# Transposing the hidden activations of a mixture of experts as rounded high and low parts

## The chip, the cores and the metric

The kernel runs on one core of one Trainium2 chip. The metric is the device time of one execution in microseconds (us), as the median of several runs.

## What is computed

The reference is a block of three layers with residual sums, over 8 sequences of 256 tokens of 256 features, 2048 tokens in all: half a feed-forward layer, an attention layer (a gated delta rule with six heads), and the same feed-forward layer again. The change touches the feed-forward layer alone, which runs twice:

```
scores = jax.nn.sigmoid(xt @ gate_w.T)
top_scores, top_idx = jax.lax.top_k(scores, TOP_K)      # 2 of 8 experts
...
h = jnp.einsum('td,edh->eth', xt, w1)
u = jnp.einsum('td,edh->eth', xt, w3)
y = jnp.einsum('eth,ehd->etd', jax.nn.silu(h) * u, w2)
routed = jnp.einsum('etd,te->td', y, combine)
shared = jax.nn.silu(xt @ sw1) * (xt @ sw3) @ sw2
return (routed + shared).reshape(b, s, d)
```

The hidden width is 176. The matrix products use fp32r, a rounded f32. To keep f32 accuracy each operand is split into a rounded high part and a low part (the rest), and a product is made of three matmuls: high by low, low by high, high by high (`acc3`, lines 341 to 343).

## The kernel before

All is written out by hand: each engine has its own instruction stream, and semaphores (`wait_ge`, `then_inc`) order them. Within an engine, instructions run in the order in which the code has them.

A feed-forward stage (`f` = 0 and 1) works through 62 jobs in the order of the list `JOBS`: 12 shared jobs (a tile of 128 tokens by the shared expert), 46 expert jobs (a tile of 128 sorted tokens by one of 8 experts, 23 tiles for each of two groups of tokens), and 4 more shared jobs. Every engine has a loop over `q`, the job, in `feed_forward`, and takes part in several jobs in one iteration:

- TensorE: `up(q)` makes h and u of job q, 6 matmuls of 352 columns; `turn_in(q + 2)`, for expert jobs, transposes the input tile `xin` (2 transposes with 128 weight columns, line 555); `turn_hidden(q - 1)` transposes the hidden activations `a` [128 tokens, 176] in two halves of 88 (line 589); `down(q - 2)` makes the output with 6 matmuls of 256 columns, with `ah` and `al` [88, 2, 128] as weights.
- ScalarE: `silu(q)` (line 896), `high_in(q + 2)` (`xh`, line 903), `high_hidden(q - 1)` (rounds the transposed activations out of PSUM into `ah`, line 910) and `result(q - 2)` (`ysb`, line 919).
- VectorE: `product(q)` (`a` = silu times u, line 1371), `low_in(q + 2)` (`xl`, line 1379), `low_hidden(q - 1)` (`al` = PSUM minus `ah`, line 1386), `add_shared(q - 2)`. In iteration 2 it also runs `route(f, 1)`, a chain of some thirty small instructions that picks the experts of group 1. In its middle the route waits for TensorE's `positions(f, 1)`, which stands ahead of `up(4)` (`POS1 = 4`) and itself waits for the first part of the route (`chosen_ok`). Late in the loop `combine(n)` adds the two expert results of the tokens of group 0.
- SyncE: `sorted_tiles(f)` issues the loads of `xin` (a ring of 4, line 398) and the stores of `ysb` (line 404) from one queue. In step i it issues load i and then store i − 6, and a store waits for its result.
- GpSimd: `gather(f, 0)` and `gather(f, 1)` fetch the results for the tokens, 16 indirect DMAs each (line 1146); each waits until all stores of its group's tiles have landed.

Most buffers (`a`, `ah`, `al`, the PSUM banks) are used in turn, two of each.

Of the kernel before, what the change touches and what calls it, by code (L numbers as in the profile page):

```python
# [5 lines left out]
ALU = mybir.AluOpType  # L6
ACT = mybir.ActivationFunctionType
AX_X = mybir.AxisListType.X
F32 = mybir.dt.float32
F32R = mybir.dt.float32r  # L10
# [3 lines left out]
P = 128  # L14
B, T, D = 8, 256, 256
# [50 lines left out]
LAST = [EXJ[g * GX + GX - 1] for g in range(NG)]  # L66
POS1 = 4
PAIRS = E // 2
# [55 lines left out]
def macaron(nc, x, wq, wk, wv, wg, wa, wb, wo, cwq, cwk, cwv, a_log, dt_bias, nw, gate_w,  # L124
# [47 lines left out]
    gl = at("gl", o + 8 * KD * E, [P, KD, E], F32R)  # L172
    o += 12 * KD * E
    XN = (o + 63) // 64 * 64
    xn = at("xn", XN, [P, NT, D])
# [14 lines left out]
    for f in range(2):  # L190
# [8 lines left out]
        for name, shape, dt in (("xin", [P, XR, D], F32), ("xh", [P, XS, KD, P], F32R), ("xl", [P, XS, KD, P], F32R),  # L199
                                ("sil", [P, 2, HID], F32), ("a", [P, 2, HID], F32),  # L200
                                ("ah", [HH, 2, 2, P], F32R), ("al", [HH, 2, 2, P], F32R),
                                ("ysb", [P, YR, D], F32), ("yg", [P, GR, D], F32),
# [70 lines left out]
    small = {}  # L273
    for n in ["z", "az", "ez", "w", "lnw", "isone", "sp", "g", "eb", "beta", "bG", "orms", "ostd"]:
        small[n] = at("sm_" + n, o, [P, NT, H])
        o += 4 * NT * H
    ge = at("ge", o, [P, 3, INST])
    o += 12 * INST
# [40 lines left out]

        "t1_ok xh_ok xl_ok up_ok silu_ok a_ok t2_ok ah_ok al_ok dn_ok y_ok sh_ok cmb_ok moe_ok "  # L320

# [179 lines left out]
    def _(pe):  # L501
# [43 lines left out]
        def feed_forward(f):  # L545
# [38 lines left out]
            def turn_hidden(q):  # L584
                pe.wait_ge(s["a_ok"], NJ * f + q + 1)
                if q >= 2:
                    pe.wait_ge(s["al_ok"], NJ * f + q - 1)
                for k in range(2):
                    mm = pe.transpose(ps[0:HH, 4 + q % 2, k * P:(k + 1) * P], t["a"][:, q % 2, k * HH:(k + 1) * HH],  # L589
                                      ident[:, C_ID:C_ID + P])  # L590
                mm.then_inc(s["t2_ok"], 1)

            def down(q):
                kind, i = JOBS[q]
                if q == 0:
                    pe.wait_ge(s["wlo_sh"], 2 * f + 2)
                if q in FIRST[:1]:
                    pe.wait_ge(s["wlo_p"], LOWS * f + LOWS)
                    pe.wait_ge(s["wlo_v"], LOWV * f + LOWV)
                pe.wait_ge(s["al_ok"], NJ * f + q + 1)  # L600
                if q >= 2:
                    pe.wait_ge(*evicted(f, q - 2))
                dst = ps[:, 6 + q % 2, 0:D]
                for k in range(2):
                    if kind == "sh":
                        wh, wl = t["w2h"][:, E, k, :], t["w2l"][:, E, k, :]
                    else:
                        e = bass.ds(expert[i], 1)
                        wh = t["w2h"][:, e, k, :].rearrange("p o c -> p (o c)")
                        wl = t["w2l"][:, e, k, :].rearrange("p o c -> p (o c)")  # L610
                    mm = acc3(pe, dst, t["ah"][:, q % 2, k, :], t["al"][:, q % 2, k, :], wh, wl, k == 0, k == 1)
                mm.then_inc(s["dn_ok"], 1)

            for q in range(NJ + 2):
                if q == POS1:
# [10 lines left out]
                if q + 2 < NJ and JOBS[q + 2][0] == "ex":  # L626
                    turn_in(q + 2)
                if 1 <= q <= NJ:
                    turn_hidden(q - 1)
                if q >= 2:  # L630
                    down(q - 2)

# [202 lines left out]
    def _(act):  # L835
# [53 lines left out]
        def feed_forward(f):  # L889
# [15 lines left out]

            def high_hidden(q):
                act.wait_ge(s["t2_ok"], NJ * f + q + 1)
                if q >= 2:
# [11 lines left out]

            for q in range(NJ + 2):
                if q < NJ:
# [3 lines left out]
                if 1 <= q <= NJ:  # L926
                    high_hidden(q - 1)
                if q >= 2 and JOBS[q - 2][0] == "ex":
                    result(q - 2)

# [138 lines left out]
        act.wait_ge(s["rgate"], 32)  # L1069
        act.copy(gh[:, :, :], gr[:, :, :]).then_inc(s["wgt_hi"], 1)  # L1070
        layernorm(0, 0)
        high_shared_up(0)
# [180 lines left out]
    def _(v):  # L1253
# [110 lines left out]
        def feed_forward(f):  # L1364
            t = ffn[f]

            def product(q):
                v.wait_ge(s["silu_ok"], NJ * f + q + 1)
                if q >= 2:
                    v.wait_ge(s["t2_ok"], NJ * f + q - 1)  # L1370
                v.tensor_tensor(t["a"][:, q % 2, :], t["sil"][:, q % 2, :], ps[:, q % 2, HID:UP],  # L1371
# [9 lines left out]

            def low_hidden(q):
                v.wait_ge(s["ah_ok"], NJ * f + q + 1)
                if q >= 2:
                    v.wait_ge(s["dn_ok"], NJ * f + q - 1)
                v.tensor_tensor(t["al"][:, q % 2, :, :], ps[0:HH, 4 + q % 2, 0:D].rearrange("p (k t) -> p k t", k=2),  # L1386
                                t["ah"][:, q % 2, :, :].bitcast(F32), ALU.subtract).then_inc(s["al_ok"], 1)

# [22 lines left out]

            for q in range(NJ + 2):
                if q < NJ:
# [3 lines left out]
                if 1 <= q <= NJ:  # L1417
                    low_hidden(q - 1)
                if q >= 2 and JOBS[q - 2][0] == "sh":
                    add_shared(q - 2)  # L1420
                if q == 2:
                    route(f, 1)
# [303 lines left out]
```

## Time and profile before

| | us |
|---|---|
| median of 3 runs | 782.52 (780.47 to 784.75) |
| the profiled execution | 780.83 |
| its span, first to last instruction | 778.8 |
| TensorE busy in the span | 511.0 (66%) |
| VectorE busy | 491.4 (63%) |
| ScalarE busy | 285.4 (37%) |
| GpSimd busy | 265.3 (34%) |

The first feed-forward stage takes the span from about 58 to 224 us, the second from about 613 us to the end. The attention layer lies between. The mean granted TensorE clock over the span was 0.829 of full speed. Busy shares are means over stages with different limits, so the rows below are taken by stretch. The profiler lists weight loads (PEld) apart from matmuls (PE), since they overlap; the start of one matmul to the start of the next is what a matmul costs in a row of them.

### The profile page before, as it was taken

The numbers are of one execution on the slowest core, as the hardware profiler recorded it, in microseconds if no ns is written. First come the engines' busy times: TensorE is split into PE (matmuls) and PEld (weight loads), VectorE is DVE, ScalarE is ACT, GpSimd is POOL, SyncE is SP. The second block draws the span as 40 slices with busy tenths as digits, with TensorE's granted clock in tenths as the row PEclk, the third lists the DMA queues.
The fourth block names the chain that finished last, engine by engine and source line by source line (L and its number), as shares of the span: only waits on it lengthen the run. The fifth ranks groups of instructions, "written<-read, shape, count | busy, mean of one in ns | idle before, by whom it ended". The sixth has DMA issues, their size and how long they took to land.

```text
span 778.8 us, 18636 instructions
## 1 busy us (share of the span) xinstructions
PE 511.0 (66%) x7110; PEld 476.9 (61%) x7110; DVE 491.4 (63%) x988; ACT 285.4 (37%) x680; POOL 265.3 (34%) x233
## 2 busy tenths in 40 slices
PE   2555799999607997563000577768363979999980
PEld 1455799999605886353000567667352979999970
DVE  3556554467555868999796157767757365445653
ACT  3424255555225788501000021212522214555530
POOL 1565610051361000796996000000434552005225
PEclk9997899999856999777555599999655679999995
DMA  9982234364220000005101750000300323436544
GB/s 267 285 282 75 89 105 128 116 198 149 82 61 0 1 1 0 1 3 91 73 0 71 119 146 4 5 5 15 73 2 27 103 73 110 124 115 196 165 119 138
DMA packets 80924, 70.41 MB, mean 90 GB/s; under 512 B 33896, under 2 KB 75336, under 8 KB 80584
## 3 DMA queue, kind: packets, MB, share of 16 engines
q1 hardware_dynamic: 73416, 51.40, 23.8%
q0 software_dynamic: 6144, 16.79, 6.9%
q8 instruction: 60, 0.98, 0.5%
q10 hardware_dynamic: 1280, 1.05, 0.5%
q14 instruction: 24, 0.20, 0.1%
HBM read 37.49 MB, written 31.72 MB: 89 GB/s over the span
## 4 chain that ended last, share of the span: by engine, by line
PE 53%; DVE 19%; POOL 10%; issue 7%; DMA 4%; ACT 4%; SPq 2%; ACTq 0%; DVEq 0%; POOLq 0%
PE ps L341 12%; PE ps L342 11%; PE ps L343 11%; PE ps L589 3%; POOL yg L1146 3%; POOL U L1218 3%; POOL tmpP L1212 3%; PE ps L555 3%; DVE ysum L1435 3%; PE ps L512 3%; DVE y L1451 2%; PE ps L774 2%; PE ps L748 2%; PE ps L754 2%; DVE vareps L1274 2%
## 5 line engine op out<-in xcount | busy, mean ns | idle before, releaser
L1146 POOL DMA_INDIRECT yg<-sorted_y,posi x64 | 61.1, 954 | 187.6 <-DMA sorted_y<-ysb 156.3
L1371 DVE TENSOR_TENSOR a<-sil,ps 128x176 f32<-128x176 f32 x124 | 41.6, 336 | 123.3 <-ACT sil L896 123.3
L1133 POOL DMA_INDIRECT sorted_x<-xn,posi x64 | 70.5, 1102 | 66.3 <-DVE posi L1357 48.0
L341 PE MATMUL ps<-w2h,al 88*128 (+1 forms) x248 | 81.5, 329 | 0.0
L896 ACT ACTIVATE sil<-ps 128x176 f32<-128x176 f32 x124 | 39.3, 317 | 106.7 <-PE ps L343 106.7
L512 PE MATMUL ps<-ident,xn 128*128 128x128 f32 x96 | 23.8, 430 | 76.4 <-DVE xn L1286 76.4
L342 PE MATMUL ps<-w2l,ah 88*128 (+1 forms) x248 | 70.9, 286 | 0.0
L343 PE MATMUL ps<-w2h,ah 88*128 (+1 forms) x248 | 70.5, 284 | 0.0
L512 PEld LDWEIGHTS ps<-ident,xn 128*128 128x128 f32 x96 | 17.2, 216 | 81.7 <-DVE xn L1286 63.7
L774 PE MATMUL ps<-R,tt 32*32 32x64 f32 x768 | 14.7, 227 | 74.2 <-DMA tt<-inv_in 71.3
L341 PE MATMUL ps<-w13h,xl 128*128 x184 | 59.8, 325 | 2.3 <-issue 2.3
L343 PE MATMUL ps<-w13h,xh 128*128 x184 | 59.5, 323 | 0.0
L774 PEld LDWEIGHTS ps<-R,tt 32*32 32x32 f32 x768 | 12.7, 113 | 76.1 <-DMA tt<-inv_in 71.5
L342 PE MATMUL ps<-w13l,xh 128*128 x184 | 59.3, 322 | 0.0
L589 PE MATMUL ps<-ident,a 128*88 128x128 f32 x248 | 49.1, 281 | 13.3 <-DVE a L1371 13.3
L1386 DVE TENSOR_TENSOR al<-ps,ah 88x256 fp32r<-88x256 f32 x124 | 51.1, 412 | 2.4 <-ACT ah L910 1.8
L910 ACT CAST ah<-ps 88x256 fp32r<-88x256 f32 x124 | 46.1, 372 | 13.0 <-PE ps L589 12.6
L341 PEld LDWEIGHTS ps<-w2h,al 88*128 88x128 f32 x248 | 48.2, 194 | 1.1 <-DVE al L1386 0.8
L342 PEld LDWEIGHTS ps<-w2l,ah 88*128 88x128 f32 x248 | 48.3, 195 | 0.0
L343 PEld LDWEIGHTS ps<-w2h,ah 88*128 88x128 f32 x248 | 47.8, 193 | 0.0
L1108 POOL MEMSET ones_b<- 128x128 bf16 x2 | 0.4, 204 | 133.9 <-DVE xres L1639 131.9
L919 ACT COPY ysb<-ps 128x256 f32<-128x256 f32 x92 | 34.3, 373 | 26.9 <-PE ps L343 26.9
(209 smaller groups left out, 1588.6 us busy)
## 6 DMA issues: line engine op xcount, KB each, us to landing
xin<-sorted_x SPq DMA_DIRECT2D x92, 128.0 KB, 2.2
sorted_y<-ysb SPq DMA_DIRECT2D x92, 128.0 KB, 1.7
sorted_x<-zero SPq DMA_DIRECT2D x8, 736.0 KB, 10.5
r<-in_L_ffn_w_dram SPq DMA_DIRECT2D x32, 176.0 KB, 4.7
r<-in_L_ffn_w_dram SPq DMA_DIRECT2D x4, 704.0 KB
xres<-_attn_hidden_states_dram SPq DMA_DIRECT2D x8, 256.0 KB, 8.5
X<-tri_out SPq DMA_DIRECT2D x1, 1536.0 KB, 6.4
inv_in<-U SPq DMA_DIRECT2D x1, 1536.0 KB, 5.1
```

Of the source, the lines that this page charges most:

```text
L341: pe.matmul(dst, ll, rh, start=start, stop=False, **kw)
L342: pe.matmul(dst, lh, rl, start=False, stop=False, **kw)
L343: return pe.matmul(dst, lh, rh, start=False, stop=stop, **kw)
L512: mm = pe.transpose(ps[:, m % 4, k * 2 * P + (n % 2) * P:k * 2 * P + (n % 2) * P + P], xn[:, src, k * P:(k + 1) * P], ident[:, C_ID:C_ID + P])
L589: mm = pe.transpose(ps[0:HH, 4 + q % 2, k * P:(k + 1) * P], t["a"][:, q % 2, k * HH:(k + 1) * HH], ident[:, C_ID:C_ID + P])
L774: mm = pe.matmul(ps[r, 2 + g, v], tt[r, (g * NC + c) * H + h, :], R[r, g, v], start=True, stop=True)
L896: act.activation(t["sil"][:, q % 2, :], ps[:, q % 2, 0:HID], ACT.Silu).then_inc(s["silu_ok"], 1)
L910: act.copy(t["ah"][:, q % 2, :, :], ps[0:HH, 4 + q % 2, 0:D].rearrange("p (k t) -> p k t", k=2)).then_inc(s["ah_ok"], 1)
L1133: pool.indirect_dma_start(sorted_x[g][:, :], bass.IndirectOffsetOnAxis(ap=ffn[f]["posi"][:, g, n * TOP + k:n * TOP + k + 1], axis=0), xn[: ...
L1146: pool.indirect_dma_start(t["yg"][:, slot % GR, :], None, sorted_y[g][:, :], bass.IndirectOffsetOnAxis(ap=ffn[f]["posi"][:, g, n * TOP + k ...
L1371: v.tensor_tensor(t["a"][:, q % 2, :], t["sil"][:, q % 2, :], ps[:, q % 2, HID:UP], ALU.mult).then_inc(s["a_ok"], 1)
L1386: v.tensor_tensor(t["al"][:, q % 2, :, :], ps[0:HH, 4 + q % 2, 0:D].rearrange("p (k t) -> p k t", k=2), t["ah"][:, q % 2, :, :].bitcast(F3 ...
```

## The change

The high and low parts of the hidden activations are now made before the transposition, in token order, by two new buffers `th` and `tl` [128, 2, 176]. ScalarE rounds `a` into `th`; VectorE subtracts into `tl`. TensorE transposes both with ordinary fp32r matmuls against a rounded identity `ident_r`: 4 matmuls a job (high and low, two halves each) in place of 2 transposes. The results then go from PSUM to `ah` by a ScalarE copy as before and to `al` by a VectorE copy. Both parts fill one PSUM bank.

The pipeline is one iteration longer: the hidden transposition in iteration q belongs to job q − 2 and the down product to job q − 3. `positions(f, 1)` moves ahead of `up(2)`, and `route(f, 1)` into iteration 1. `ident_r` is made once by ScalarE at the start. To make room, three small tiles of the attention layer take the places of tiles that are dead by then.

```
-POS1 = 4
+POS1 = 2
...
+    ident_r = at("ident_r", o, [P, P], F32R)
+    o += 4 * P
...
+                                ("th", [P, 2, HID], F32R), ("tl", [P, 2, HID], F32R),
...
-    for n in ["z", "az", "ez", "w", "lnw", "isone", "sp", "g", "eb", "beta", "bG", "orms", "ostd"]:
+    for n in ["z", "az", "ez", "w", "lnw", "isone", "sp", "g", "eb", "beta"]:
...
+    for n, dead in (("bG", 5), ("orms", 3), ("ostd", 2)):
+        small[n] = at("sm_" + n, o - 4 * NT * H * dead, [P, NT, H])
...
 TensorE:
             def turn_hidden(q):
-                pe.wait_ge(s["a_ok"], NJ * f + q + 1)
+                if q == 0:
+                    pe.wait_ge(s["idr_ok"], 1)
+                pe.wait_ge(s["tl_ok"], NJ * f + q + 1)
                 if q >= 2:
+                    pe.wait_ge(s["ah_ok"], NJ * f + q - 1)
                     pe.wait_ge(s["al_ok"], NJ * f + q - 1)
-                for k in range(2):
-                    mm = pe.transpose(ps[0:HH, 4 + q % 2, k * P:(k + 1) * P], t["a"][:, q % 2, k * HH:(k + 1) * HH],
-                                      ident[:, C_ID:C_ID + P])
+                for i, part in enumerate(("th", "tl")):
+                    for k in range(2):
+                        mm = pe.matmul(ps[0:HH, 4 + q % 2, (2 * i + k) * P:(2 * i + k + 1) * P],
+                                       t[part][:, q % 2, k * HH:(k + 1) * HH], ident_r[:, :], start=True, stop=True)
                 mm.then_inc(s["t2_ok"], 1)
...
+                pe.wait_ge(s["ah_ok"], NJ * f + q + 1)
                 pe.wait_ge(s["al_ok"], NJ * f + q + 1)
...
-            for q in range(NJ + 2):
+            for q in range(NJ + 3):
...
-                if 1 <= q <= NJ:
-                    turn_hidden(q - 1)
-                if q >= 2:
-                    down(q - 2)
+                if 2 <= q <= NJ + 1:
+                    turn_hidden(q - 2)
+                if q >= 3:
+                    down(q - 3)
...
 ScalarE:
             def high_hidden(q):
+                act.wait_ge(s["a_ok"], NJ * f + q + 1)
+                if q >= 2:
+                    act.wait_ge(s["t2_ok"], NJ * f + q - 1)
+                act.copy(t["th"][:, q % 2, :], t["a"][:, q % 2, :]).then_inc(s["th_ok"], 1)
+
+            def high_turned(q):
                 act.wait_ge(s["t2_ok"], NJ * f + q + 1)
...
                 if 1 <= q <= NJ:
                     high_hidden(q - 1)
-                if q >= 2 and JOBS[q - 2][0] == "ex":
-                    result(q - 2)
+                if 2 <= q <= NJ + 1:
+                    high_turned(q - 2)
+                if q >= 3 and JOBS[q - 3][0] == "ex":
+                    result(q - 3)
...
+        act.wait_ge(s["const_in"], 16)
+        act.copy(ident_r[:, :], ident[:, C_ID:C_ID + P]).then_inc(s["idr_ok"], 1)
...
 VectorE:
             def product(q):
                 v.wait_ge(s["silu_ok"], NJ * f + q + 1)
                 if q >= 2:
-                    v.wait_ge(s["t2_ok"], NJ * f + q - 1)
+                    v.wait_ge(s["th_ok"], NJ * f + q - 1)
+                    v.wait_ge(s["tl_ok"], NJ * f + q - 1)
...
             def low_hidden(q):
+                v.wait_ge(s["th_ok"], NJ * f + q + 1)
+                if q >= 2:
+                    v.wait_ge(s["t2_ok"], NJ * f + q - 1)
+                v.tensor_tensor(t["tl"][:, q % 2, :], t["a"][:, q % 2, :], t["th"][:, q % 2, :].bitcast(F32),
+                                ALU.subtract).then_inc(s["tl_ok"], 1)
+
+            def low_turned(q):
...
-                v.tensor_tensor(t["al"][:, q % 2, :, :], ps[0:HH, 4 + q % 2, 0:D].rearrange("p (k t) -> p k t", k=2),
-                                t["ah"][:, q % 2, :, :].bitcast(F32), ALU.subtract).then_inc(s["al_ok"], 1)
+                v.tensor_copy(t["al"][:, q % 2, :, :],
+                              ps[0:HH, 4 + q % 2, D:2 * D].rearrange("p (k t) -> p k t", k=2)).then_inc(s["al_ok"], 1)
...
-                if q == 2:
+                if q == 1:
                     route(f, 1)
```

How this stands in the instruction streams: first TensorE in an expert job, from the last up matmul to the first down matmuls. Names are the tiles; a number behind a name tells buffers of the same name apart. Before:

```order
L343 MATMUL ps<-w13h_70,xh_78 128x352
L555 MATMUL ps<-ident,xin_76 128x128 x2
L589 MATMUL ps<-ident,a_81 88x128 x2
L341 ISA
L341 MATMUL ps<-w2h_72,al_83 128x256
L342 REGISTER_ALU
L342 MATMUL ps<-w2l_73,ah_82 128x256
```

After:

```order
L348 MATMUL ps<-w13h_71,xh_79 128x352
L560 MATMUL ps<-ident,xin_77 128x128 x2
L598 MATMUL ps<-ident_r,th_83 88x128 x2
L598 MATMUL ps<-ident_r,tl_84 88x128 x2
L346 ISA
L346 MATMUL ps<-w2h_73,al_86 128x256
L347 REGISTER_ALU
```

The one row of two transposes has become two rows of two matmuls, and the down product behind them belongs to a job one iteration older.

Then TensorE at the start of the first stage, ahead of `positions(0, 1)` (L536 before, L541 after). Before:

```order
L343 MATMUL ps<-w13h_70,xhi 128x352
L589 MATMUL ps<-ident,a_81 88x128 x2
L341 MATMUL ps<-w2h_72,al_83 128x256
L342 MATMUL ps<-w2l_73,ah_82 128x256
L343 MATMUL ps<-w2h_72,ah_82 128x256
L341 MATMUL ps<-w2h_72,al_83 128x256
L342 MATMUL ps<-w2l_73,ah_82 128x256
L343 MATMUL ps<-w2h_72,ah_82 128x256
L536 MATMUL ps<-chosen_106,before_b_107 128x72
```

After:

```order
L346 MATMUL ps<-w13h_71,xlo 128x352
L347 MATMUL ps<-w13l_72,xhi 128x352
L348 MATMUL ps<-w13h_71,xhi 128x352
L346 MATMUL ps<-w13h_71,xlo 128x352
L347 MATMUL ps<-w13l_72,xhi 128x352
L348 MATMUL ps<-w13h_71,xhi 128x352
L541 MATMUL ps<-chosen_109,before_b_110 128x72
L545 MATMUL ps<-chosen_109,ones_b_111 128x64
```

Before, four up products, three hidden transpositions and two down products stand ahead of it; after, two up products.

Last VectorE at the same place. Before, from the first two products to the route's first two instructions (L1322, L1324):

```order
L1371 TENSOR_TENSOR a_81<-sil_80,ps 128x176 [waits silu_ok] x2
L1386 TENSOR_TENSOR al_83<-ps,ah_82 88x256 [waits ah_ok]
L1371 TENSOR_TENSOR a_81<-sil_80,ps 128x176 [waits t2_ok,silu_ok]
L1386 TENSOR_TENSOR al_83<-ps,ah_82 88x256 [waits ah_ok]
L1392 SCALAR_TENSOR_TENSOR xres<-ps,xres 128x256 [waits dn_ok]
L1322 TENSOR_TENSOR gt_86<-sc_87 128x512 [waits sig_ok]
L1324 TENSOR_TENSOR gt_86<-gt_86,ident 128x512 [waits dch]
```

After, to the route's choice of experts, `chosen` (the route begins at L1342):

```order
L1392 TENSOR_TENSOR a_82<-sil_81,ps 128x176 [waits silu_ok] x2
L1407 TENSOR_TENSOR tl_84<-a_82,th_83 128x176 [waits th_ok]
L1342 TENSOR_TENSOR gt_89<-sc_90 128x512 [waits sig_ok]
L1344 TENSOR_TENSOR gt_89<-gt_89,ident 128x512 [waits dch]
L1346 TENSOR_REDUCE rank_91<-gt_89 128x64 [waits dch]
L1347 TENSOR_REDUCE less_92<-gt_89 128x64
L1348 TENSOR_TENSOR rank_91<-rank_91,less_92 128x64 [waits dch]
L1349 TENSOR_TENSOR chosen_109<-rank_91,ident 128x64 [waits dch]
```

The third product, both low parts out of PSUM and the first shared result have moved behind the route; one subtraction in token order (`tl`) stands ahead of it.

## Rows read from the trace of the kernel before

**Rows 1.** Busy time by stretch: us, then PE, PEld, DVE, ACT, POOL busy (instructions), clock.

```profile
120.00:126.00 6.00, 6.00 (x48) 5.93 (x46) 2.87 (x9) 3.35 (x12) 0.00 (x0) 1.00 0.39 115
174.00:180.00 6.00, 6.00 (x47) 5.94 (x46) 4.87 (x14) 3.45 (x12) 2.19 (x3) 1.00 0.64 196
```

**Rows 2.** Timeline of an expert job: start us, us, engine, line, operation, idle before.

```profile
120.40 0.32 PE L341 MATMUL ps<-w13h,xl 128*128 x1
...
121.36 0.43 SPq L398 DMA_DIRECT2D xin<-sorted_x  x1
121.37 0.38 PE L555 MATMUL ps<-ident,xin 128*128 128x128 f32 x2
...
122.52 0.33 PE L341 MATMUL ps<-w13h,xl 128*128 x1
...
123.12 0.32 SPq L404 DMA_DIRECT2D sorted_y<-ysb  x1
...
123.48 0.43 SPq L398 DMA_DIRECT2D xin<-sorted_x  x1
```

**Rows 3.** Timeline of two shared jobs, TensorE's hidden transposition.

```profile
202.30 0.38 PE L589 MATMUL ps<-ident,a 128*88 128x128 f32 x2
...
204.19 0.38 PE L589 MATMUL ps<-ident,a 128*88 128x128 f32 x2
```

**Rows 4.** Timeline, TensorE, gate scores at clock 1.00 and at 0.50.

```profile
53.89 0.25 PE L341 MATMUL ps<-gh,xlo 128*128 128x8 f32 x1
54.00 0.25 PE L342 MATMUL ps<-gl,xhi 128*128 128x8 f32 x1
...
603.64 0.35 PE L342 MATMUL ps<-gl,xhi 128*128 128x8 f32 x1
603.86 0.35 PE L343 MATMUL ps<-gh,xhi 128*128 128x8 f32 x1
```

**Rows 5.** Groups by shape: line, engine, shapes, count, busy us, mean ns, idle before.

```profile
L1386 DVE TENSOR_TENSOR al<-ps,ah 88x256 fp32r<-88x256 f32 x124 | 51.1, 412 | 2.4 <-ACT ah L910 1.8
...
L1371 DVE TENSOR_TENSOR a<-sil,ps 128x176 f32<-128x176 f32 x124 | 41.6, 336 | 123.3 <-ACT sil L896 123.3
L896 ACT ACTIVATE sil<-ps 128x176 f32<-128x176 f32 x124 | 39.3, 317 | 106.7 <-PE ps L343 106.7
...
L341 PEld LDWEIGHTS ps<-w13h,xl 128*128 128x128 f32 x184 | 34.6, 188 | 2.7 <-issue 2.7
...
L589 PEld LDWEIGHTS ps<-ident,a 128*88 128x88 f32 x248 | 29.3, 125 | 15.7 <-DVE a L1371 14.4
L555 PEld LDWEIGHTS ps<-ident,xin 128*128 128x128 f32 x184 | 25.7, 140 | 2.0
```

**Rows 6.** Line 704, plain f32, six matmuls in the code: ns min/median/max.

```profile
L704 PE MATMUL ps<-rhsd,ident x12: 592/592/1222, 317.7 to 324.1; 128*128 128x512 f32 x12
```

**Rows 7.** DMA issues, median us to landing: stretches from 100, 150, 160, 700 us.

```profile
xin<-sorted_x SPq DMA_DIRECT2D x21, 128.0 KB, 2.2
...
xin<-sorted_x SPq DMA_DIRECT2D x5, 128.0 KB, 3.0
...
xin<-sorted_x SPq DMA_DIRECT2D x12, 128.0 KB, 2.5
...
xin<-sorted_x SPq DMA_DIRECT2D x17, 128.0 KB, 2.3
```

**Rows 8.** Timeline, TensorE around the route of group 1, both stages.

```profile
76.18 0.21 PE L536 MATMUL ps<-chosen,before_b 128*128 128x72 bf16 x1 [2.17 <-DVE chosen L1329]
...
81.42 0.65 PE L589 MATMUL ps<-ident,a 128*88 128x128 f32 x2 [3.77 <-DVE a L1371]
...
623.98 0.21 PE L536 MATMUL ps<-chosen,before_b 128*128 128x72 bf16 x1 [2.15 <-DVE chosen L1329]
...
629.22 0.65 PE L589 MATMUL ps<-ident,a 128*88 128x128 f32 x2 [3.32 <-DVE a L1371]
```

**Rows 9.** Timeline, GpSimd, first gather of group 1.

```profile
204.33 0.95 POOL L1146 DMA_INDIRECT yg<-sorted_y,posi  x1 [21.58 <-DMA sorted_y<-ysb]
```

More of the change, by code:

```diff
@@ L318, in macaron @@
         "sc_ok sig_ok chosen_ok pos_ok posi_ok owner_ok disp0 disp1 "
-        "t1_ok xh_ok xl_ok up_ok silu_ok a_ok t2_ok ah_ok al_ok dn_ok y_ok sh_ok cmb_ok moe_ok "
+        "t1_ok xh_ok xl_ok up_ok silu_ok a_ok idr_ok th_ok tl_ok t2_ok ah_ok al_ok dn_ok y_ok sh_ok cmb_ok moe_ok "
         "cbz pj_ok pj_ev tap_ok conv_ok tq_ok tq_ev dch "
@@ L919, in result @@
                 act.copy(t["ysb"][:, i % YR, :], ps[:, 6 + q % 2, 0:D]).then_inc(s["y_ok"], 1)
-            for q in range(NJ + 2):
+            for q in range(NJ + 3):
                 if q < NJ:
@@ L1410, in combine @@
                         e.then_inc(s["st_ok"], 1)
-            for q in range(NJ + 2):
+            for q in range(NJ + 3):
                 if q < NJ:
@@ L1418, in feed_forward @@
                     low_hidden(q - 1)
-                if q >= 2 and JOBS[q - 2][0] == "sh":
-                    add_shared(q - 2)
-                if q == 2:
+                if 2 <= q <= NJ + 1:
+                    low_turned(q - 2)
+                if q >= 3 and JOBS[q - 3][0] == "sh":
+                    add_shared(q - 3)
+                if q == 1:
                     route(f, 1)
```

## The prediction, made before the changed kernel was run

> **What bounds the kernel now.** I read the busy shares by stretch first, then the engine timelines inside one expert job and one shared job, then the landing times of the DMAs, and last the chain that ended last. In the steady part of both feed-forward stages TensorE never rests: in the stretch from 120 us it is busy 6.00 of 6.00 us at granted clock 1.00, VectorE 2.87, ScalarE 3.35; while the gather of group 0 runs, VectorE rises to 4.87 [rows 1]. So the period of a job is TensorE's own work. An expert job's first up matmul starts at 120.40 and the next one's at 122.52: 2.12 us [rows 2]. A shared job, which has no transposition of its input, takes 204.19 − 202.30 = 1.89 us [rows 3]. The difference, 0.23 us for two f32 transposes with 128 moving columns, gives 0.115 us for one. A job's hidden transposition (2 of them) thus costs 0.23 us, and there are 124 jobs. Of these, 118 (59 in each stage: 12 shared, 46 expert and the one that runs beside the last expert result) lie ahead of the moment that starts the end of the stage: the gather of group 1 on GpSimd, which sat 21.58 us waiting for the last store of an expert tile [rows 9]. What the four last shared jobs do after that is covered by 16 gathers.
>
> **TensorE's part.** Removed: 2 f32 transposes per job, 0.23 us. Added: 4 fp32r matmuls with 88 weight columns and 128 moving columns. The trace has none of this size, so they are bounded by neighbours. Nearest from one side: the gate scores, fp32r with 128 weight columns and only 8 moving ones, start 0.11 us apart at full clock (53.89, 54.00), 0.22 at half (603.64, 603.86) [rows 4]. With 8 columns to stream, this spacing must be the weight load. The loads themselves say the same: an fp32r load of 128 columns shows 188 ns, an f32 transposing one 140 ns for 128 and 125 ns for 88 columns [rows 5], so fp32r loads cost more and loads get cheaper with fewer columns. If the load goes with the columns, a new matmul costs 0.11 × 88/128 = 0.076 us, four 0.305: +0.075 us per job. Streaming is below that: an expert job's twelve large matmuls stream 6 × 352 + 6 × 256 = 3648 columns in 2.12 − 4 × 0.115 = 1.66 us, so 128 columns take 0.058. If the load is paid as for 128 columns, four cost 0.44: +0.21. If an fp32r matmul under 256 columns is worked as plain f32 is, the price goes to 0.21 each (twice the gate's spacing, as the plain f32 matmul's records are two per matmul, 592 ns each [rows 6]): four 0.85, +0.62. If the load hides wholly, four cost 0.23: +0.0. I take +0.075, since two rows (125 against 140 ns) show that a load shortens with its columns, and the gate's 8-column record lasts 0.25 us, which is what one pass behind a load would leave. Sum: 118 × 0.075 = 8.9 us; ends 0 and 73.5.
>
> The Trainium skill ("TensorE: Matmul & The Clock Gate", section LDWEIGHTS) puts a load at its column count over 1.2 GHz, whatever the rows. That rule would give 0.073 us for 88 columns, estimated from the page, and so nearly the same sum, about 7 us. The trace agrees with it at full clock for 128 columns (0.11 us against 0.107) and not at half clock, where the spacing doubles.
>
> **The load queue.** The step that the diff does not show is on SyncE. It issues store(i−6) and then load(i+1), and a store waits for its result. Before, load and use are far apart: the load issued at 121.36 serves an input transposition two iterations later, at about 125.6, 4.2 us for a landing of 2.2 us [rows 2, 7]. Now a result comes one iteration later, so the store and every load behind it do too. A load then serves the transposition that starts in 4.2 − 2.1 = 2.1 us. That closes a loop over two iterations: from an input transposition (121.37) to the load issue at the end of the same iteration (123.48) 2.11 us plus the added 0.075, then a landing, then the next transposition but one. Period ≥ (2.19 + landing)/2. With 2.2 us landing this is 2.195 us, the same as TensorE's 2.12 + 0.075. It is no longer hidden, only level. Where the gather runs, landings are 3.0 us (5 loads) and 2.5 us (12 loads) [rows 7], so the period becomes 2.60 and 2.35: 5 × 0.40 + 12 × 0.155 = 3.9 us in the first stage. In the second, 17 loads at 2.3 us: 1 us. For wake-ups and scatter in the other 58 expert jobs I add 0.05 us each, an estimate, 3 us. Sum 8 us; ends 0 (loop never late) and 16 (landings 0.4 us worse everywhere they touch).
>
> **One iteration more.** The last expert tile's down product is three iterations behind its up product, not two, and its store starts the gather. One shared period each stage: 2 × (1.89 + 0.075) = 3.9 us. This has nothing to hide it, as GpSimd waits just there.
>
> **Start of each stage.** VectorE's route(1) moves from after the third product to after the second, and TensorE's positions(1) from iteration 4 to 2. Before, TensorE stood 2.17 us for the choice and 3.77 us for the product behind the route, in the second stage 2.15 and 3.32 us [rows 8]. Now the route starts some 2 to 4 us earlier (an estimate: the third product, with the up product it waits for, and the first result no longer stand ahead of it). But TensorE gets less done ahead of and under it: when the route ends, one up, two hidden transpositions and two downs fewer are behind it, 0.96 + 0.5 + 1.4 = 2.9 us at full clock (1.66 us divided by columns is 0.96 for six up and 0.70 for six down matmuls). Against that, part of this now runs in the half-clock stretch that either order must pass after the wait, which gives back up to 2 us. So −1.3 and +1.3: I take 0, range −3 to +5.
>
> **VectorE and ScalarE.** Added per job: a subtraction of 128×176 on VectorE, nearest the product at 336 ns; the low part turns from a subtraction (412 ns) into a copy of the same shape, at most as long [rows 5]. ScalarE gets a copy of 128×176, nearest the silu at 317 ns. At most 0.34 and 0.32 us per job against idle time of 2.12 × (1 − 2.87/6) = 1.1 us and 0.94 us: hidden. In the gather stretch VectorE works 4.87 of 6, 1.72 us of a 2.12-us job; with 0.3 more it is 2.0 of 2.2, and the low part tl(q−2) is wanted by TensorE about 2.4 us after up(q−1) ends, while a combine delays it. I put 1 us for eight combines per stage, range 0 to 4. The rounded identity (one ScalarE copy while the inputs still load) and the shared slots of three small tiles wait for nothing new and cost nothing; without the cover of the input DMAs the copy would cost 0.3 us.
>
> **Sum.** 8.9 + 8 + 3.9 + 0 + 1 = 21.8 us. The profiled execution took 780.83 us around its span of 778.8 us; the median of the runs is 782.52. So 782.5 + 21.8 = 804.3 us.
>
> **Rivals.** (a) *Loads as for 128 columns.* TensorE's part 118 × 0.21 = 25; the load loop then decides only under the first gather, 3 us; tail 4, VectorE 1: +33, 816 us. For it: no fp32r weight load below 128 columns exists in the trace. (b) *Fewer than 256 columns cost as plain f32.* 73.5 + 5 + 0.5 = +79, 861 us; then no DMA is ever late. Against it stands the gate's single short record per matmul. (c) *Load wholly hidden.* TensorE's part 0, so the load loop alone sets the period, (2.11 + 2.2)/2 + 0.05 = 2.2 us and more under the gather: +10, tail and VectorE 5: 797 us. (d) *Faster.* The waits for the route [rows 8] come to 11.4 us. If the earlier route took them all away, with (c) and no late loads, the sum is −11.4 + 3.8 + 1 = −6.6, 776 us. It decides only if TensorE finds as much work beside the route as before, which the order denies it: it has two up products ahead of the positions, not four. (e) *Nothing measurable*: (c) without the loop, +4 or less, 785 us.
>
> **How the numbers follow.** Forecast 0.44 (797 to 812), (a) 0.25 (808 to 828), (b) 0.13, (c) 0.10 (790 to 802), (e) 0.05, (d) 0.03. The range from 790 to 830 holds the forecast, (a) and (c), 0.79. About 0.5% either way, 4 us, is what a measurement here can tell from no change: faster 0.03, same 0.05, slower 0.92.
>
> **What would show it.** In the profile after: the spacing of the four new matmuls (0.076, 0.11, 0.21 or 0.058 us) and the expert period (2.20 us; 2.33 in (a), 2.74 in (b)). Idle time of TensorE ahead of the input transposition, released by a DMA, longest under the gather: the load queue; if there is none, that step is wrong. Last store of expert tiles to end of span unchanged, and one more period ahead of it. TensorE's wait ahead of positions(1) grows to about 5 us, the one behind the route stays near 3. Wrong altogether would be a period below 2.12 us, or time gained at the start beyond 3 us.

## The result: 4.3% slower, more than forecast

| | before | after |
|---|---|---|
| median of 4 runs, us | 783.63 (780.47 to 788.06) | 818.64 (814.74 to 832.34) |
| the profiled execution | 780.83 | 817.55 |
| its span | 778.8 | 815.4 |
| TensorE busy | 511.0 | 528.2 |
| VectorE, ScalarE busy | 491.4, 285.4 | 522.4, 318.1 |

The ratio is 1.0426, 95% interval 1.0349 to 1.0503: 35 us more by the medians, where 22 were forecast. (Single executions that a disturbance had lengthened are left out of the ratio.)

The profile after, by stretch, beside [rows 1] (columns as there; the last two are the mean busy share of the DMA engines and GB/s):

```profile
114.00:120.00 6.00, 4.36 (x36) 4.28 (x36) 2.62 (x8) 3.04 (x10) 0.00 (x0) 1.00 0.32 89
120.00:126.00 6.00, 6.00 (x51) 5.70 (x50) 3.32 (x11) 4.10 (x14) 0.00 (x0) 1.00 0.38 114
174.00:180.00 6.00, 5.73 (x48) 5.42 (x47) 4.54 (x14) 3.83 (x13) 2.77 (x3) 1.00 0.60 181
```

TensorE is no longer busy all the time in the expert jobs. From 120 to 126 it is; just before, it rests 1.64 of 6 us, at the same granted clock of 1.00 (2.4 GHz) and with no gather running.

What it waits for stands in the view of the tile `xin`, after (line, count, ns min/median/max; then idle us and times):

```profile
L560 PE MATMUL ps<-ident,xin x184: 270/272/466, 92.3 to 774.9; 128*128 128x128 f32 x184
...
who waited for it (us, times):
  PEld ps L560: 24.0, 28
...
  PE ps L560: 15.8, 17
...
DMA to landing us min/median/max: 2.0/2.2/4.1
```

and the same view of the kernel before, where nobody is listed as waiting:

```profile
L555 PE MATMUL ps<-ident,xin x184: 270/271/275, 94.7 to 740.8; 128*128 128x128 f32 x184
...
DMA to landing us min/median/max: 1.9/2.2/4.0
```

The loads take the same time in both. TensorE's sequencer meets them as a wait of a weight load (24.0 us in 28 waits; the matmul's own 15.8 us I read as parts of the same waits). The timeline shows one such wait, where a job's input transposition should have come 2.23 us after the last and came 4.04 us after it (111.66 to 115.70):

```profile
111.66 0.43 SPq L403 DMA_DIRECT2D xin<-sorted_x  x1
111.66 0.38 PE L560 MATMUL ps<-ident,xin 128*128 128x128 f32 x2
111.80 0.38 PE L598 MATMUL ps<-ident_r,th 128*88 128x128 f32 x2
...
112.02 0.32 PE L598 MATMUL ps<-ident_r,tl 128*88 128x128 f32 x2
...
115.70 0.20 PEld L560 LDWEIGHTS ps<-ident,xin 128*128 128x128 f32 x2 [1.93 <-DMA xin<-sorted_x]
```

The load issued at 111.66 serves the very next input transposition, some 2.2 us later; it took 4.0 us. In the kernel before, the load has 4.2 us [rows 2], and even its slowest landing of 4.0 us fits.

I timed the two stages of the feed-forward piece by piece, from the first start of an up matmul to the first gather behind the last expert store (GpSimd's long wait, as in [rows 9]):

| us | before, stage 1 / 2 | after | after, store one place later |
|---|---|---|---|
| first up to first input transposition | 36.47 / 29.58 | 34.03 / 28.26 | 34.05 / 31.19 |
| 45 rounds of expert jobs | 97.88 / 97.41 | 115.32 / 119.38 | 103.45 / 104.14 |
| from there to the gather | 11.74 / 11.76 | 16.50 / 14.42 | 14.40 / 14.41 |
| median round | 2.12 | 2.29, 2.30 | 2.23 |

After, most rounds last 2.23 to 2.30 us, but 28 of the 90 last 2.5 to 4.3; before, 4 are longer than 2.5. Both stages together grew by 43 us, the whole span by 36.6: the attention layer and its surroundings, whose instructions are the same, took 6.5 us less in this execution. That is taken up at the end.

### The profile page after: what moved, and what is told of

Same layout as the page of the kernel before. It is cut to its first block, busy times and chain, and to the rows that moved or that the text cites. A ratio compares the mean times of both kernels' runs of the same rounds, so it can differ in the third digit from the quotient of the medians.

```text
span 815.4 us, 19625 instructions
## 1 busy us (share of the span) xinstructions
PE 528.2 (65%) x7358; PEld 487.0 (60%) x7358; DVE 522.4 (64%) x1112; ACT 318.1 (39%) x805; POOL 261.5 (32%) x233
## 4 chain that ended last, share of the span: by engine, by line
PE 46%; DVE 18%; DMA 12%; POOL 9%; issue 7%; ACT 4%; SPq 3%; POOLq 0%; DVEq 0%; ACTq 0%
PE ps L346 10%; PE ps L347 9%; PE ps L348 9%; DMA xin<-sorted_x 8%; PE ps L598 4%; DVE ysum L1465 3%; POOL U L1238 3%; PE ps L560 3%; POOL tmpP L1232 3%; POOL yg L1166 2%; PE ps L517 2%; PE ps L784 2%; DVE y L1481 2%; DMA yg<-sorted_y,posi 2%; PE ps L764 2%
## 5 line engine op out<-in xcount | busy, mean ns | idle before, releaser
L1153 POOL DMA_INDIRECT sorted_x<-xn,posi x64 | 66.4, 1038 | 62.0 <-DVE posi L1377 43.7
L346 PE MATMUL ps<-w2h,al 88*128 (+1 forms) x248 | 77.4, 312 | 0.3
L517 PE MATMUL ps<-ident,xn 128*128 128x128 f32 x96 | 23.1, 421 | 78.6 <-DVE xn L1306 78.6
L1414 DVE CAST al<-ps 88x256 fp32r<-88x256 f32 x124 | 51.4, 414 | 1.2 <-ACT ah L926 0.9
L1400 DVE TENSOR_TENSOR xl<-ps,xh 128x256 fp32r<-128x256 f32 x92 | 39.1, 425 | 19.7 <-ACT xh L913 18.9
L560 PE MATMUL ps<-ident,xin 128*128 128x128 f32 x184 | 37.7, 287 | 16.4 <-DMA xin<-sorted_x 15.8
L598 PE MATMUL ps<-ident_r,th 128*88 128x128 f32 x248 | 46.0, 268 | 1.6 <-DVE tl L1407 1.6
```

What stands on the lines that cost most here:

```text
L346: pe.matmul(dst, ll, rh, start=start, stop=False, **kw)
L517: mm = pe.transpose(ps[:, m % 4, k * 2 * P + (n % 2) * P:k * 2 * P + (n % 2) * P + P], xn[:, src, k * P:(k + 1) * P], ident[:, C_ID:C_ID + P])
L560: mm = pe.transpose(ps[:, 2 + x_ % 2, k * P:(k + 1) * P], t["xin"][:, x_ % XR, k * P:(k + 1) * P], ident[:, C_ID:C_ID + P])
L598: mm = pe.matmul(ps[0:HH, 4 + q % 2, (2 * i + k) * P:(2 * i + k + 1) * P], t[part][:, q % 2, k * HH:(k + 1) * HH], ident_r[:, :], start=Tr ...
L1153: pool.indirect_dma_start(sorted_x[g][:, :], bass.IndirectOffsetOnAxis(ap=ffn[f]["posi"][:, g, n * TOP + k:n * TOP + k + 1], axis=0), xn[: ...
L1414: v.tensor_copy(t["al"][:, q % 2, :, :], ps[0:HH, 4 + q % 2, D:2 * D].rearrange("p (k t) -> p k t", k=2)).then_inc(s["al_ok"], 1)
```

## The experiments

Two explanations of the missing 13 us were tested. **Queue theory:** a store stands ahead of each load on SyncE, its result comes one round later, so loads are issued too late, and single slow landings stop TensorE. **Work theory:** the four matmuls and the two more steps are the whole cost, and the waits for loads only stand where others would. The changed kernel and three of the first four runs differ in two switches: the place of the store in the queue, and the split.

**Loads ahead** (from the changed kernel):

```
-            for i in range(NX + 6):
+            for i in range(NX + 7):
...
-                if i >= 6:
-                    store(i - 6)
+                if i >= 7:
+                    store(i - 7)
```

> The changed kernel, with the store of an expert's result one place later on SyncE's queue (store of job i-7 behind the load of job i, where it was i-6), so that a load no longer stands behind the result that now comes one round later. Queue theory: of the 35 us that the change cost, the 118 jobs' longer TensorE work is some 15 (0.13 us a job, from rounds without a wait), the tail 4, the start -2, and about 18 are TensorE's waits for a tile's load; they go, and the time falls from 818 to about 800 (794 to 804), with TensorE's wait for xin at L560 from 40 us to under 8. Work theory (the four matmuls and the two more steps are the whole of it, and the waits for loads only stand where others would): it stays at 818 within 3.

Measured: 795.56 us, ratio to before 1.0172 (1.0104 to 1.0240), 23 us less than the changed kernel. In the tile's view TensorE's weight load waits once for `xin`:

```profile
  PEld ps L560: 1.1, 1
...
  PE ps L560: 0.8, 1
```

The waits stood on the path. In the two traces the 90 rounds of expert jobs went from 234.7 to 207.6 us, 27.1 less, and they are alike now, 2.23 us nearly throughout. TensorE's own idle time in them, as far as it is listed, went from 21.6 to 5.3 us, 16.3 less, so not all of the gain is idle time. Part of the rest is the clock. In the changed kernel the granted clock fell to 0.50 (1.2 GHz) three times among the expert jobs, each time behind waits of over 1.5 us; before, and with the loads ahead, it never did. The first time:

```profile
151.18 0.42 PE L346 MATMUL ps<-w13h,xl 128*128 x1 [1.52 <-issue]
...
152.48 0.63 PE L560 MATMUL ps<-ident,xin 128*128 128x128 f32 x2
...
156.03 0.38 PE L560 MATMUL ps<-ident,xin 128*128 128x128 f32 x2
```

That round took 3.55 us with no wait inside it. The three such rounds (3.55, 3.86 and 3.77 us) are 4.5 us longer together than three of 2.23.

**The kernel before with its loads late** (`store(i - 5)`, `range(NX + 5)`, nothing else):

> The kernel before, with the store one place earlier on SyncE's queue (store of job i-5 behind the load of job i): each load stands behind a result one round too late, as in the changed kernel, and nothing else of the change is there. Queue theory: a round is then no shorter than half of store wait plus landing, some 2.2 to 2.3 us in place of 2.12, and the kernel gets slower by 18 us, to 801 (793 to 810), with a wait for xin at L555 of over 20 us. Work theory: no change, 783 within 3.

Measured: 808.58, ratio 1.0323 (1.0249 to 1.0398), 28 us more. A kernel without any new matmul lost most of what the change lost. Its view of `xin`:

```profile
  PEld ps L555: 27.9, 43
```

Its granted clock stayed at 1.00 among the expert jobs, though TensorE had single waits of 1.5 and 1.6 us there too. So late loads cost time without a fall of the clock as well, and what tips the clock was not tried.

**The split undone, all else kept** (two plain transposes of `a`, `ah` and `al` made behind them; pipeline, route and `store(i - 6)` as in the changed kernel; TensorE waits for the end of the route before job 1's transposition):

```
-                for i, part in enumerate(("th", "tl")):
-                    for k in range(2):
-                        mm = pe.matmul(ps[0:HH, 4 + q % 2, (2 * i + k) * P:(2 * i + k + 1) * P],
-                                       t[part][:, q % 2, k * HH:(k + 1) * HH], ident_r[:, :], start=True, stop=True)
+                for k in range(2):
+                    mm = pe.transpose(ps[0:HH, 4 + q % 2, k * P:(k + 1) * P], t["a"][:, q % 2, k * HH:(k + 1) * HH],
+                                      ident[:, C_ID:C_ID + P])
```

> The changed kernel with the split undone: the products are transposed by two plain transposes and split behind them, as before; the deeper pipeline, the earlier route and the queue with store i-6 stay. Queue theory: rounds end on the load as in the changed kernel, whatever TensorE does in them: 783 + 4 (tail) - 2 (start) + some 15 to 20 of load waits = 803 (797 to 812). Work theory: 785 (782 to 788), since the four matmuls are gone.

Measured: 809.84, ratio 1.0372 (1.0300 to 1.0444). The work theory falls: with its cause gone, 29 of the 35 us are still there. I had expected 803, with 15 to 20 from the queue.

**The same with the store one place later:**

> As the run with the split undone, and the store one place later (i-7). Both theories: 785 (781 to 789), tail 4 and start -2 over the kernel before. The difference between this and the changed kernel with the later store is the price of the split alone: 15 us by the queue theory (0.13 a job), over 30 by the work theory.

Measured: 780.39, ratio 0.9991 (0.9952 to 1.0030): the deeper pipeline and the earlier route together cost nothing in the total. In the profiled stages this nothing is a sum: the starts took 3.9 and 2.6 us less than before, the rounds 1.6 and 1.5 more, the ends 2.2 and 1.9 more. The four kernels give a table (medians):

| us | store i-6 | store i-7 | queue |
|---|---|---|---|
| split | 818.64 | 795.56 | 23.1 |
| no split | 809.84 | 780.39 | 29.5 |
| price of the split | 8.8 | 15.2 | |

By these medians the two costs seem to overlap, but that is not shown. The medians hold unchanged code too, which varies by several us (last section), and the ratio of each run to the kernel before is known only to some 3 to 6 us. The profiled stages alone, 327.9, 301.6, 310.7 and 285.5 us in the order of the table's rows, give 26 and 25 for the queue and 17 and 16 for the split: there the costs add. With the loads in time, the split costs 15.2 us by the medians and 16 in the stages.

**Which part of the split.** Next, three runs with the store at i-7, against 795.56 with the split and 780.39 without. First, four plain transposes of `th` and `tl` in place of the fp32r matmuls (`pe.transpose(..., t[part]....bitcast(F32), ident)`):

> The changed kernel with the later store (795.6), and th and tl transposed by four plain f32 transposes in place of four fp32r matmuls. If the matmul's kind sets its price: a plain transpose of 88 columns stands 0.115 us from the next (0.23 for the two, rows 2), the fp32r matmul 0.088, so 4 x 0.027 x 118 = 13 us more, 808 (803 to 813). If both kinds cost alike here (the fp32r matmul's 268 ns is near the transpose's 281), 796 (793 to 799).

Measured: 804.12, median round 2.34 us. The round grew by 0.11 us, as foreseen; the total by 8.6 where 13 stood. An f32 transpose of 88 columns costs more than an fp32r matmul of them.

Second, `th` and `tl` made but not used:

```
-                for i, part in enumerate(("th", "tl")):
...
+                    mm = pe.transpose(ps[0:HH, 4 + q % 2, k * P:(k + 1) * P], t["a"][:, q % 2, k * HH:(k + 1) * HH],
...
+                v.tensor_tensor(t["al"][:, q % 2, :, :], ps[0:HH, 4 + q % 2, 0:D].rearrange("p (k t) -> p k t", k=2),
+                                t["ah"][:, q % 2, :, :].bitcast(F32), ALU.subtract).then_inc(s["al_ok"], 1)
```

> The changed kernel with the later store, the steps th on ScalarE and tl on VectorE kept, with their waits, but the product itself is transposed by two plain transposes and split behind them, as before; th and tl are made and not used. If the 15 us of the split (795.6 less 780.4) are TensorE's two more matmuls: 780 (777 to 784). If they are the two added steps on ScalarE and VectorE, or the chain through them: 795 (791 to 799).

Measured: 786.25 (779.53 to 794.70), ratio 1.0116 (1.0041 to 1.0191), between the two. The rounds decide: from the timeline, an expert job's input and hidden transposition, first in this run, two jobs in a row:

```profile
126.75 0.38 PE L560 MATMUL ps<-ident,xin 128*128 128x128 f32 x2
126.97 0.38 PE L597 MATMUL ps<-ident,a 128*88 128x128 f32 x2
...
128.86 0.38 PE L560 MATMUL ps<-ident,xin 128*128 128x128 f32 x2
129.08 0.38 PE L597 MATMUL ps<-ident,a 128*88 128x128 f32 x2
```

then with the four matmuls (the run with loads ahead):

```profile
126.93 0.38 PE L560 MATMUL ps<-ident,xin 128*128 128x128 f32 x2
127.06 0.38 PE L598 MATMUL ps<-ident_r,th 128*88 128x128 f32 x2
127.28 0.32 PE L598 MATMUL ps<-ident_r,tl 128*88 128x128 f32 x2
...
129.16 0.38 PE L560 MATMUL ps<-ident,xin 128*128 128x128 f32 x2
```

2.11 us with the two steps and without the matmuls, 2.23 with them. The steps on ScalarE and VectorE add nothing to a round. Over both stages, from first up to the gather, the run with the steps takes 288.7 us and the one without them 285.5: some 3 us. The 6 us between the medians are more than that, but the interval of this run's ratio is 12 us wide; how much of it belongs to the steps stays open.

Third, `th`'s two matmuls left out (`enumerate(("tl",))`):

> The changed kernel with the later store (795.6), and th's two matmuls left out: only tl is transposed, so the hidden vectors lack their high part. If TensorE sets every round, with 0.086 us for each fp32r matmul (from rounds of 2.235 us with four, and 2.12 with two plain transposes): 2 x 0.086 x 118 = 20 less, 775 (770 to 781), rounds of 2.06. If VectorE, ScalarE or a load comes last as soon as TensorE is shorter than 2.12: 780 to 783, rounds of 2.12.

Measured: 784.38, ratio 1.0043 (1.0003 to 1.0082), a miss in the total by 9 us. The rounds went the expected way:

```profile
126.83 0.38 PE L560 MATMUL ps<-ident,xin 128*128 128x128 f32 x2
126.97 0.38 PE L598 MATMUL ps<-ident_r,tl 128*88 128x128 f32 x2
...
128.91 0.38 PE L560 MATMUL ps<-ident,xin 128*128 128x128 f32 x2
```

2.08 us. Both stages together are 17.3 us shorter than with the four matmuls (284.3 against 301.6); the rest of this execution was 6.6 us longer in unchanged code. So TensorE still sets the round below 2.12 us. The two omitted matmuls cost 0.154 us by the median rounds (2.234 and 2.080), 0.077 each. The two that remain cost 2.08 − (2.12 − 0.23) = 0.19, so the first pair of a job pays some 0.035 us on top, if the plain transposes cost 0.23; what it pays this for was not tried.

**The split in the old pipeline:** `turn_hidden(q - 1)`, `down(q - 2)` and their partners on ScalarE and VectorE, `range(NJ + 2)`, the rest as in the changed kernel.

> The changed kernel's split in the pipeline of before: transposition one round after the first layers, second layers two rounds after, queue with store i-6, route early. If the deeper pipeline is needed: th stands on ScalarE behind the silu and the xh of the round, so TensorE, done with its input transposition 0.2 to 0.3 us after the first layers, waits for silu 0.32, xh 0.42, th 0.34 and tl 0.33: some 1.2 us in a job, 118 jobs 140 us, 930 (890 to 960). If the chain would have found room: 796 (792 to 800).

Measured: 978.60, ratio 1.2533 (1.2452 to 1.2613). This is outside the 890 to 960 expected, on the slow side. In this order of the work the deeper pipeline, which brings the queue's trouble, is needed. A job of this run, in its timeline:

```profile
142.50 0.32 ACT L906 ACTIVATE sil<-ps 128x176 f32<-128x176 f32 x1 [0.59 <-PE ps L348]
142.72 0.37 ACT L913 CAST xh<-ps 128x256 fp32r<-128x256 f32 x1
...
142.99 0.34 ACT L920 CAST th<-a 128x176 fp32r<-128x176 f32 x1
...
143.47 0.33 DVE L1407 TENSOR_TENSOR tl<-a,th 128x176 fp32r<-128x176 f32 x1
143.85 0.23 PEld L598 LDWEIGHTS ps<-ident_r,th 128*88 128x88 f32 x2 [1.41 <-DVE tl L1407]
```

Silu, `xh`, `th` and `tl` follow one another, with TensorE's 1.41 us of idle time behind them. The round is 3.64 us, 1.4 over the 2.23 above; I had added up 1.2. What I left out are the starts of the stages, 48.3 and 47.0 us, 30 us more together than with the loads ahead.

**The early route alone**, in the kernel before (`POS1 = 2`, `route` in iteration 1):

> The kernel before, with the second group's route one round earlier on VectorE and its positions before round 2 on TensorE, as in the changed kernel, and a wait of TensorE for the end of the route before the transposition of job 1. Theory (the start gains 2 us a feed-forward at most, seen in the time of up 5 with 83.20 and 81.27): 780 (776 to 783). Rival (TensorE waits for the route wherever it stands): 783 or more.

Measured: 785.61, ratio 1.0070 (1.0028 to 1.0112). The expectation falls. From first up to first input transposition it took 36.7 us in stage 1 and 31.2 in stage 2, against 36.5 and 29.6 before. TensorE's waits in this stretch add up to 13.6 and 7.1 us, against 12.2 and 5.5: by itself the earlier route adds to them. With the deeper pipeline as well, and without the split, the stretch takes 32.5 and 27.0 us and the waits are 11.1 and 4.9. The timeline of stage 1, before and then with the early route:

```profile
68.15 0.65 PE L589 MATMUL ps<-ident,a 128*88 128x128 f32 x2 [6.24 <-DVE a L1371]
```

```profile
67.36 0.65 PE L592 MATMUL ps<-ident,a 128*88 128x128 f32 x2 [6.48 <-DVE a L1374]
72.47 0.24 PE L536 MATMUL ps<-chosen,before_b 128*128 128x72 bf16 x1 [4.46 <-DVE chosen L1332]
```

**The store still later.** Two runs at i-8, with and without the split:

> The changed kernel with the store two places later (i-8 behind load i). One place later left 1.9 us of waits for loads, so nothing is to be had: 795 (791 to 799), if the queue theory holds and its step is the one place by which the pipeline grew. If each place later gives something of its own (stores and loads in each other's way on the queue, or results late for the gather): another 5 to 20 us either way.

Measured: 797.28 (791.57 to 802.07), ratio 1.0235 (1.0164 to 1.0306), no different from i-7. With the split, one place is what the pipeline grew, and one place is what the queue wanted.

> The split undone, deeper pipeline and early route kept, store two places later (i-8). With i-7 it had 5.0 us of waits for loads and 99.2 us for 45 rounds of experts where the kernel before has 97.9, and began the experts 4 us sooner after the first up. If these waits go, it is 2 to 3 us faster than with i-7 and than the kernel before: 778 (774 to 782), ratio 0.997. If the gate scores' clock between the stages covers that: 781, ratio 1.000.

Measured: 778.80, ratio 0.9963 (0.9922 to 1.0005). The rounds of experts took 97.96 and 97.74 us, again as before (with i-7 99.51 and 98.95), and both stages 282.8 us against 284.8 in the kernel before. That is 2 us in the records, not resolved in the total. No version with the split beat the kernel before.

## Why the prediction fell short

The time, 818.64, lies inside the range, but in its upper part and outside the forecast's own range of 797 to 812. It lies in the range of rival (a), 808 to 828, whose mechanism the rows exclude: by the number alone one would have taken the wrong one. The queue, the dearer transposition and the longer end were named; the queue's term was far too small, and the account of the start missed a wait.

- **The load queue: 8 us, with an upper end of 16. Measured 23 by the medians, 26 in the two stages.** This is the step that failed. The loop was right: lead of 2.1 us, rounds "only level" at a landing of 2.2 us, and in the quiet stretch 2.23 to 2.30. The error lay in feeding it the median landing of a stretch [rows 7] and halving what was over. A median hides the one load in a few that needs 3 to 4 us; such a load delays TensorE by its whole excess, 1.93 us in the row above, and the quick ones around it give nothing back. The maximum of 4.0 us stood in the view of the tile before. The sum also had no term for the half-clock rounds that followed waits (4.5 us over three full-clock ones). The Trainium skill ("DMA: Bandwidth & Descriptors", Latency and other measured facts) gives HBM access as 0.2 us on average and 2 us at high load. The spread of landings here, 2.0 to 4.1 us, is as wide; but slow ones also came at 89 GB/s, with the DMA engines busy 0.32, so load alone does not show as their cause.
- **TensorE's part: 8.9 us (0.075 a job). Measured 0.115 a round, 13.6 us for 118.** The matmul's price was right: 0.077 in a row against 0.076. Missing was the 0.035 us of the first pair. Rival (a)'s 0.11 and rival (b)'s 0.21 for each are excluded by the same rows. "TensorE: Matmul & The Clock Gate" (Back-to-back issue gap) of the Trainium skill has 81 ns for each matmul in a stream of weight loads and matmuls with 128 moving columns; the 0.077 us of the fp32r matmuls here is near it, the 0.11 of the plain transposes is not.
- **One iteration more: 3.9 us.** From the last input transposition to the gather the kernel without the split and with the late store takes 13.91 and 13.65 us against 11.74 and 11.76: 2.2 and 1.9 us, 4.1 together. The term was right; in the changed kernel the end grew by more, 4.8 and 2.7 us, with the split and late loads in it.
- **Start of each stage: 0, range −3 to +5.** After: −2.4 and −1.3 us, −3.7 together, a little beyond the gainful end of the range and of what the prediction called wrong. TensorE's waits around the route, beside [rows 8]:

```profile
72.51 0.24 PE L541 MATMUL ps<-chosen,before_b 128*128 128x72 bf16 x1 [10.34 <-DVE chosen L1349]
78.03 0.37 PE L598 MATMUL ps<-ident_r,th 128*88 128x128 f32 x2 [0.84 <-DVE tl L1407]
...
635.62 0.24 PE L541 MATMUL ps<-chosen,before_b 128*128 128x72 bf16 x1 [4.58 <-DVE chosen L1349]
641.14 0.37 PE L598 MATMUL ps<-ident_r,th 128*88 128x128 f32 x2 [0.80 <-DVE tl L1407]
```

I foresaw 5 us ahead of the positions (10.34 and 4.58) and 3 behind (0.84 and 0.80). What I overlooked is the wait of 6.24 us for the first product in stage 1, in the kernel before. The waits mostly moved: those of stage 1 add up to 12.2 us before and 11.2 after, those of stage 2 to 5.5 and 5.4. The remaining 1.4 and 1.2 us fit what the code shows: ahead of the first input transposition TensorE has one hidden transposition and one down product fewer to do (0.23 and 0.70 us by the prediction's figures); they come back at the end of the stage.
- **VectorE and ScalarE: 1 us, range 0 to 4.** Some 3 us over both stages, none in a median round. The copy of the low part out of PSUM cost what the subtraction did (414 ns against 412 [rows 5]), as the bound allowed:

```profile
L1414 DVE CAST al<-ps 88x256 fp32r<-88x256 f32 x124 | 51.4, 414 | 1.2 <-ACT ah L926 0.9
...
L920 ACT CAST th<-a 128x176 fp32r<-128x176 f32 x124 | 42.0, 339 | 3.3 <-DVE a L1392 3.3
L1407 DVE TENSOR_TENSOR tl<-a,th 128x176 fp32r<-128x176 f32 x124 | 41.4, 333 | 0.3 <-ACT th L920 0.2
```

With the queue at its measured 23 us and the rest as forecast, the sum would have been 36.8. The low rivals (c), (d) and (e) each lacked what the rows show: the matmuls cost more than the transposes, and the loop bites.

## What to carry to other kernels

Whoever deepens a pipeline by one stage should look at every queue in which something of the last stage stands ahead of something for the first: here one store on SyncE, invisible in the diff, cost 23 of 35 us by the medians, and moving it one place cured that. Compare the lead of a transfer (issue to use) with its slowest landing, not its median: the waits here came from single landings, and the quick ones did not make up for them. And price an engine's part by its steady rounds, since medians of totals differ here by more than the effect of a step.

## What the runs showed beside that

**Unchanged code in two speeds.** From the first stage's gather to the second stage's first up, in the kernel before 409.3 us, after 403.0, in the run with the early route 412.8, with the steps alone 404.3. The places of the attention layer's small tiles do not decide it: the changed kernel with the loads ahead has the same code there and took 408.8, with two matmuls left out 412.1. The stretches of 20 us just ahead of the second stage show how the granted clock differs; the kernel before:

```profile
573.67:593.67 20.00, 12.68 (x66) 11.73 (x64) 10.65 (x36) 5.46 (x9) 0.00 (x0) 0.50 0.01 2
593.67:613.67 20.00, 13.87 (x64) 13.17 (x65) 9.63 (x16) 5.50 (x9) 15.80 (x13) 0.50 0.22 79
```

and the changed kernel:

```profile
587.18:607.18 20.00, 11.46 (x73) 10.50 (x73) 12.54 (x30) 7.42 (x13) 3.12 (x2) 0.59 0.01 2
607.18:627.18 20.00, 10.83 (x64) 10.12 (x65) 12.21 (x27) 5.50 (x9) 13.37 (x11) 0.59 0.17 59
```

Level 0.50 (1.2 GHz) throughout in one, 0.59 in the mean in the other, and the gate scores' matmuls start 0.22 us apart at the one level and 0.11 at the other [rows 4]. In both, TensorE has gaps between its matmuls there. What tips an execution to one or the other was not tried.

**An f32 transpose is dearer than a rounded matmul with an identity.** For 88 weight columns some 0.11 us against 0.077. Four plain transposes cost the round 0.22 us more than two, four rounded matmuls 0.115.
